# Leaky step of a graph attention layer: the Relu part goes to PSUM in pieces, and the row s1 lies whole in SBUF

### What is the reference?

```python
def reference(x, adj, L0_gnn_W, L0_gnn_b, L1_gnn_W, L1_gnn_a):
    # layer 0: the first 25 neighbours of every node, their features' maximum, one matmul
    h = jnp.maximum(_layernorm(x), 0.0)
    vals, idx = jax.lax.top_k(jnp.where(adj != 0, -arange(N), -inf), 25)
    agg = where(valid, h[idx], -inf).max(axis=2)          # and max(agg, 0) for a degree <= 25
    x = x + relu(concatenate([h, agg]) @ W0 + b0)
    # layer 1
    inp = jnp.maximum(_layernorm(x), 0.0)
    h = inp @ W                                           # (8, 2048, 256)
    s1, s2 = h @ a[:256, 0], h @ a[256:, 0]
    e = jax.nn.leaky_relu(s1[:, :, None] + s2[:, None, :], negative_slope=0.4)
    att = softmax(where(adj > 0, e, -1e20), axis=1)
    return x + gelu(att @ h)
```

### What was edited?

The banks `ps_n` of PSUM (two of 512 fp32) held the upper half of `s1` for all graphs but the last. Now `s1_all` in SBUF holds the whole row, and `ps_n` is used as two buffers for the Relu part. ACT writes it as four activations of 512 (before: one of 2048, into the SBUF tile `lk`), each waiting until DVE has read what the bank held; the first two pieces of an item stand where the whole stood, the last two later in ACT's order: after `hcat` for the item of buffer 1, at the end of the step for that of buffer 0. DVE reads the Relu part from PSUM, waits for each piece, and writes `lk`; it now takes over the waits for `av_done` and for the store of the DRAM half. Items of the last graph keep the old form.

```diff
             def relu_part(i, j, jj, u, drain):
                 act.wait_ge(S["val_ready"], firsts(i) + 1)
+                if i < (NB - 1) * 32:
+                    relu_half(i, j, jj, 0)
+                    return
                 act.wait_ge(S["av_done"], i - 2 if drain else i)
-                act.wait_ge(p_stored[jj], min(firsts(i) // 2, (NB - 1) * PAIRS) * 16)
+                act.wait_ge(p_stored[jj], (NB - 1) * PAIRS * 16)
                 nc.scalar.activation(lk_of(jj, u, drain)[:, :], val[jj][:, :], ACT.Relu, scale=1 - SLOPE,
                                      bias=s2p[:, bass.ds(j, 1)]).then_inc(S["relu_ready"], 1)
+
+            def relu_half(i, j, jj, half):
+
+                for p in range(half * HALF, half * HALF + HALF, PIECE):
+                    k = firsts(i) * (N // PIECE) + p // PIECE
+                    if k >= 2 and k % 4 == 1:
+                        act.wait_ge(S["leaky_ready"], k // 4)
+                    elif k >= 2:
+                        act.wait_ge(S["relu_read"], (k - 2) // 4 * 3 + (k - 2) % 4 + 1)
+                    nc.scalar.activation(ps_n[:, k % 2 * PIECE:(k % 2 + 1) * PIECE], val[jj][:, p:p + PIECE], ACT.Relu,
+                                         scale=1 - SLOPE, bias=s2p[:, bass.ds(j, 1)]).then_inc(S["relu_ready"], 1)
...
                     nc.scalar.copy(hcat[:, :, :], ps_t[:, :].rearrange("p (k n) -> p k n", n=P)).then_inc(S["cat_ready"], 1)
+                if rest and it - 1 < (NB - 1) * 32:
+                    relu_half(it - 1, j1, 1, 1)
                 if fl is not None:
                     flush(fl)
...
                 if n:
                     norm_pair(PAIRS + v, u, xn[u])
+                if start and not drain:
+                    relu_half(it, j, 0, 1)
...
-            def s1_of(i):
-
-                if i >= (NB - 1) * 32:
-                    return s1_all[:, 0:HALF], s1_all[:, HALF:N]
-                return s1_all[:, 0:HALF], ps_n[:, :]
-
...
                     ins = V.tensor_tensor_reduce(out=val[jj][:, p:p + PIECE], in0=off[:, p:p + PIECE],
-                                                 in1=s1_of(i)[p // HALF][:, p % HALF:p % HALF + PIECE], scale=1.0, scalar=-3e38,
+                                                 in1=s1_all[:, p:p + PIECE], scale=1.0, scalar=-3e38,
                                                  op0=ALU.add, op1=ALU.max, accum_out=m_p[:, jj, q:q + 1])
...
             def item_leaky(o, i, jj, u, drain):
 
                 q = lk_of(jj, u, drain)
-                dve.wait_ge(S["relu_ready"], firsts(i) + 1)
+                if i >= (NB - 1) * 32:
+                    dve.wait_ge(S["relu_ready"], (NB - 1) * TILES * (N // PIECE) + firsts(i) - (NB - 1) * TILES + 1)
+                    for p in range(0, N, PIECE):
+                        ins = V.scalar_tensor_tensor(out=q[:, p:p + PIECE], in0=val[jj][:, p:p + PIECE], scalar=SLOPE,
+                                                     in1=q[:, p:p + PIECE], op0=ALU.mult, op1=ALU.add)
+                    ins.then_inc(S["leaky_ready"], 1)
+                    return
+                dve.wait_ge(S["av_done"], i)
+                dve.wait_ge(p_stored[jj], firsts(i) // 2 * 16)
                 for p in range(0, N, PIECE):
+                    k = firsts(i) * (N // PIECE) + p // PIECE
+                    dve.wait_ge(S["relu_ready"], k + 1)
                     ins = V.scalar_tensor_tensor(out=q[:, p:p + PIECE], in0=val[jj][:, p:p + PIECE], scalar=SLOPE,
-                                                 in1=q[:, p:p + PIECE], op0=ALU.mult, op1=ALU.add)
-                ins.then_inc(S["leaky_ready"], 1)
+                                                 in1=ps_n[:, k % 2 * PIECE:(k % 2 + 1) * PIECE], op0=ALU.mult, op1=ALU.add)
+                    ins.then_inc(S["relu_read"] if p + PIECE < N else S["leaky_ready"], 1)
...
-                for h, part in enumerate(s1_of((b - 1) * 32)):
-                    o.mark(V.tensor_copy(part, s1_acc[:, h * HALF:(h + 1) * HALF]))
+                o.mark(V.tensor_copy(s1_all[:, :], s1_acc[:, :]))
...
-                pe.wait_ge(S["val_ready"], (NB - 1) * TILES)
+                pe.wait_ge(S["leaky_ready"], (NB - 1) * TILES)
```

More of the change, by code:

```diff
@@ L173, in graph_layers @@
             "h_done", "h_saved", "h_copied", "s_copied",
-            "blocked_ready", "val_ready", "relu_ready", "leaky_ready", "exp_ready", "hz_ready", "av_done",
+            "blocked_ready", "val_ready", "relu_ready", "relu_read", "leaky_ready", "exp_ready", "hz_ready", "av_done",
             "sweep_done", "gelu_done", "xo_in", "res_ready", "out_stored", "order")}
```

### What does the profiler show before the change?

How to read it: one execution, slowest core, us unless ns; L and a number is a source line. 1 busy time by engine, 2 the same in 40 slices (tenths; PEclk the granted TensorE clock), 3 DMA queues, 4 the chain that set the end, 5 groups by cost and what they waited for, 6 DMA issues and landing times. The chain is left out here.

```text
span 4284.9 us, 43700 instructions
## 1 busy us (share of the span) xinstructions
PE 2678.6 (63%) x13568; PEld 1997.2 (47%) x13568; DVE 3347.2 (78%) x7261; ACT 1963.2 (46%) x2364; POOL 3099.6 (72%) x3205
## 2 busy tenths in 40 slices
PE   2334446666666676566666666666666666666669
PEld 2222235444454554455444544455445445545457
DVE  5666689966898669986799768996689866998655
ACT  4222255632665236643466325553256532664146
POOL 5777777777777777777777777777777777777720
PEclk8555556777777777777777777777777767777779
DMA  6555556666666766666666666667666666666531
GB/s 211 169 158 181 175 183 215 209 221 217 204 214 208 232 214 196 216 219 227 202 217 204 224 214 214 216 198 230 209 213 219 206 220 225 193 214 203 175 109 55
DMA packets 412751, 860.10 MB, mean 201 GB/s; under 512 B 67299, under 2 KB 248422, under 8 KB 396134
## 3 DMA queue, kind: packets, MB, share of 16 engines
q0 software_dynamic: 153600, 419.64, 31.8%
q1 hardware_dynamic: 258918, 437.67, 30.2%
HBM read 714.43 MB, written 142.61 MB: 200 GB/s over the span
## 5 line engine op out<-in xcount | busy, mean ns | idle before, releaser
L411 POOL DMA_INDIRECT gb<-h_table,idx x3200 | 3098.9, 968 | 1012.2 <-issue 962.1
L980 PE MATMUL ps_av<-hz,lk 128*128 128x256 f32 x3712 | 1123.1, 469 | 118.6 <-DVE hz L817 118.6
L730 DVE TENSOR_REDUCE hl<-gb 128x256 f32<-128x3328 f32 x128 | 740.5, 5785 | 401.5 <-DMA gb<-h_table,idx 401.1
L980 PEld LDWEIGHTS ps_av<-hz,lk 128*128 128x128 f32 x3712 | 884.7, 245 | 351.9 <-issue 192.1
L730 DVE TENSOR_REDUCE gb<-gb 128x256 f32<-128x3328 f32 x128 | 748.6, 5848 | 10.5 <-DMA gb<-h_table,idx 10.5
L1035 PE MATMUL ps_l<-cf,hl 128*128 128x128 f32 x512 | 117.5, 373 | 673.9 <-issue 485.2
L1039 PE MATMUL ps_l<-w,hcat 128*128 128x256 f32 x1024 | 455.0, 622 | 86.4 <-ACT hcat L542 86.4
L542 ACT COPY hcat<-ps_l 128x512 f32<-128x512 f32 x128 | 74.9, 585 | 832.3 <-PE ps_l L1035 832.3
L428 ACT ACTIVATE sg<-ps_c 128x1024 bf16<-128x1024 bf16 x256 | 259.9, 1015 | 377.1 <-PE ps_c L956 358.3
L1035 PEld LDWEIGHTS ps_l<-cf,hl 128*128 128x128 f32 x512 | 77.1, 187 | 720.6 <-issue 720.6
L1039 PEld LDWEIGHTS ps_l<-w,hcat 128*128 128x128 f32 x1024 | 307.5, 314 | 194.3 <-ACT hcat L542 130.5
(11 more groups left out here) (130 smaller groups left out, 3634.9 us busy)
## 6 DMA issues: line engine op xcount, KB each, us to landing
ad<-in_adj SPq DMA_DIRECT2D x128, 1024.0 KB
p_rest<-lk SPq DMA_DIRECT2D x112, 512.0 KB, 3.5
lk<-p_rest SPq DMA_DIRECT2D x112, 512.0 KB, 4.1
gb<-h_table,idx POOLq DMA_INDIRECT x3200
edges_t<-stage SPq DMA_DIRECT2D x32, 1024.0 KB, 7.0
edge<-edges_t SPq DMA_DIRECT2D x64, 512.0 KB, 6.7
xl<-in_x SPq DMA_DIRECT2D x128, 128.0 KB, 5.5
hl<-h_table SPq DMA_DIRECT2D x128, 128.0 KB, 5.7
```

The source lines that it names most:

```text
L411: pool.indirect_dma_start(gb[c][:, s + (c > 0), :], None, table[tb], bass.IndirectOffsetOnAxis(idx[u][:, k:k + 1], 0)).then_inc(gathered[c ...
L730: V.tensor_reduce(dst, gb[c][:, :, :].rearrange("p k c -> p c k"), AX.X, ALU.max).then_inc(maxed[c], 1)
L980: ins = T.matmul(accumulator(k), lk_of(jj, u, drain)[:, k * P:(k + 1) * P], hz[jj][:, :], start=False, stop=False)
```

### What were the times without the change?

| what | value |
|---|---|
| time, median of 3 runs | 4294.53 us |
| time of the profiled execution | 4286.7 us |
| its span | 4284.9 us |
| POOL busy | 3099.6 us (72%), 3205 instructions |
| DVE busy | 3347.2 us (78%), 7261 instructions |
| TensorE matmuls busy | 2678.6 us (63%) |
| ACT busy | 1963.2 us (46%), 2364 instructions |
| DMA queues | 860.10 MB, mean 201 GB/s |

### What did the forecast say?

The prediction took GpSimd's gathers to bound the kernel, with the vector engine nearly tied in sweep 0. It summed 22 us less from gathers and 12 us more from the hand-over to 10 us less: 4285 us, range 4258 to 4318.

### What happened to the run time?

The kernel now needs 0.54% less time.

| | before | changed |
|---|---|---|
| time, median of 5 runs | 4294.53 us (4292.38 to 4299.97) | 4274.04 us (4265.65 to 4277.43) |
| ratio, 95% interval | | 0.9946 (0.9934 to 0.9957) |
| span of the profiled execution | 4284.9 us | 4263.8 us |
| gathers, POOL busy | 3098.9 us | 3063.8 us |
| POOL waited for DVE, times | 16.9 us, 39 | 32.6 us, 44 |

Run again beside other kernels, the changed kernel had the ratio 0.9943 (0.9930 to 0.9957), with medians of 4262.07 against 4284.72 us. It is 20 to 25 us faster.

What follows compares the result with a forecast made beforehand.

Steps and rivals of the forecast that it cites:

- GpSimd sets the pace: Whole kernel: 25 gathers at 1.25 us make 31.25 us a step, 4000 us in 128 steps; the rest is start and drain.
- 22 us less from the gathers: Gathers in 56 steps: 0.65 us saved beside leaky, 0.25 us lost beside the value operations, net 0.4 us a step.
- 12 us more from the hand-over: Relu pieces from ACT to DVE: leaky grows from 2.49 to about 2.8 us; up to 17 us reach GpSimd, 12 taken.
- The leaky of buffer 1 is the one that matters: Leaky ahead of the maximum freeing the gather buffer: its longer time, 0.3 us in each of 56 steps, may reach GpSimd.
- ACT's added time is free: Relu part on ACT in four pieces of about 0.585 us: 0.33 us more per item falls in ACT's idle time.

### Why was the prediction right, and where its terms were off?

The medians went from 4294.53 to 4274.04 us, 20 us less (23 us by the ratio, 0.9946), where 10 us less was forecast. The way was right and the mechanism of the gain was right, but the size is twice the forecast. The range, 4258 to 4318 us, would also have held no effect at all.

**Main cause.** The leaky operation of the vector engine adds 0.4 times the value to the Relu part, four pieces of 512 columns for an item. While it ran with both inputs in SBUF, single ones of GpSimd's indirect gathers took up to 1.47 us instead of 0.94; with the Relu part read from PSUM they take 0.95. Time lost by gathers beside the leaky fell from 42.3 to 0.2 us. GpSimd sets the pace, so this is the kernel's time. Two runs show it: with the changed kernel's order and pieces kept, and only the Relu buffers and the upper half of `s1` exchanged between PSUM and SBUF, the ratio was 1.0052 instead of 0.9943 to 0.9946, some 45 us; and the kernel before with one operand of leaky taken from PSUM (the Relu part left out of the result) had 0.9928. The Trainium skill ("SBUF — State Buffer", section "Who interferes with whom") says that a two-input operation with both inputs in SBUF contends with GpSimd's reads; the runs agree. It adds, as an inference, that the making of DMA descriptors isn't held up by it. Here single gathers took 1.32 and 1.38 us instead of 0.95, so for indirect gathers that doesn't hold. What it is that a gather reads, no run shows.

**GpSimd sets the pace: right.** In fourteen profiles with spans from 4238.6 to 4308.2 us, what is left after the gathers' excess time and the wait for the vector engine is 4205 to 4209 us.

**22 us less from the gathers: right in kind, too small.** The gathers became 35.1 us shorter, from 3098.9. Beside the leaky 42 us went (36 us were forecast, 0.65 us in 56 steps). For the value operation, which adds `s1` and now reads it from SBUF in four pieces instead of two, 14 us of longer gathers were charged; it took back 3.2 us (19.8 to 23.0). This is the term that was most mis-sized. The forecast took each further piece in SBUF to draw out gathers, but only gathers that begin in the first 1.1 us of such an operation are: 89 of 104 there, none of the 127 that began beside the later pieces. With `s1` whole in SBUF alone the time didn't change (0.9992). The prediction left out the copy of `s1`, once for each graph: as one copy of 2048 columns into SBUF it drew seven gathers out to 1.56 to 1.86 us, 5.4 us lost against 1.8.

**12 us more from the hand-over: the size was near, the reason was wrong.** GpSimd's wait for the vector engine did rise, by 15.7 us in one profile and 11.2 in another, and the leaky did grow from 2.49 to 2.73 us. But the hand-over alone didn't reach GpSimd: with the buffers exchanged, so that the hand-over stayed (23.8 us of waiting for ACT) and the gathers were long again, GpSimd waited 15.9 us for the vector engine, no more than the 16.9 us of before. When other vector work filled the pause, and the vector engine's wait for ACT fell from 20.1 to 3.3 us, the time stayed (0.9953); and GpSimd's wait rose by 8.1 us in a kernel that has no hand-over, but shorter gathers. So GpSimd arrives sooner at a maximum that isn't taken sooner: a large part of the added wait is gain given back, and how much of it the hand-over adds once the gathers are short isn't settled. The step that failed is the one from "the leaky grows" to "GpSimd waits for it"; that the 12 us came near the measured rise is luck.

**"The leaky of buffer 1 is the one that matters": wrong.** Each step of the first half of a graph has two leaky operations: that of buffer 1 ahead of the maximum that frees the gather buffer, that of buffer 0 at the step's end. An added operation of 0.42 us in each of 56 steps cost 6 us behind the leaky of buffer 1 (not resolved from nothing) and 22 us behind that of buffer 0. Behind buffer 1's the vector engine next waits for TensorE, 23.4 us in those 56 steps, and with three operations added 3.5 us of that wait were left and the time rose by 44 of 71 us. The prediction looked for a path from the arrival of data to the freeing maximum, and didn't see that this path goes through TensorE there in part of the steps. With one operation these waits took up 10 of 24 us, so they explain the cheaper place only in part.

**ACT's added time is free: nothing speaks against it.** It grew by 49.6 us (1963.2 to 2012.8), more than the 37 us forecast. A piece takes 685 ns and not 585; back to back, two take 1.30 us. ACT kept 838.0 us of waiting ahead of `hcat`.

**Open.** The kernel before with leaky reading PSUM may be about 7 us ahead of the changed kernel (0.9928 against 0.9943 to 0.9946), though the intervals overlap. It has neither the hand-over nor the two further SBUF pieces, but neither of these cost anything that could be measured by itself. Nor is it settled why 0.5 us less vector time a step, at either place, brought nothing that the times resolve (0.9945 and 0.9946) though the wait for the vector engine fell by 7 to 14 us in the profiles.

### What carries over to other kernels?

When GpSimd issues indirect DMAs without a pause, look at the duration of single ones beside each vector operation: the mean moved only from 968 to 957 ns, but it was 3200 times 11 ns. If two free PSUM banks can hold one operand of a vector operation, give them to the operation whose collisions cost most, 42 us for leaky against 20 us for the value operation here, and compare placements by swapping buffers under one schedule. Ask which gathers are drawn out and when they begin, not only how many operations read two SBUF tiles: here the later pieces of an unbroken run cost nothing, while a pause of 0.18 us in the run raised the loss beside the leaky from 42.3 to 57.8 us. To learn what vector time at a place is worth, add a known small operation there: the price was 6 us (within the noise of nothing) at one place and 22 us at another for the same 24 us. When a wait seems to hide added work, count it in the steps that have the work: of 337.1 us, only 23.4 lay in them.

### What did the runs show of the hardware?

- A gather's loss beside a two-SBUF-input operation is partial: 0.24 to 0.43 us on 0.946 us in the rows shown, not the length of the operation (0.69 us a piece, 2.49 us for four).
- It depends on when the gather begins. Of 106 gathers that began in the first 1.1 us of a leaky of 2.5 us, 102 took over 1.0 us; of 172 that overlapped it but began before it or later in it, none. With the leaky in two runs of 1.3 us it was 215 of the 218 that began in the first 1.1 us of either.
- The vector operation is not slower for it: a leaky piece took 680 to 690 ns with the Relu part in SBUF or in PSUM, and a value piece 677 to 685 ns in either form.
- A copy of 2048 fp32 columns from SBUF to SBUF took 1.22 us, as long as one of 1024 columns from SBUF to PSUM, and the gather beside it took 1.56 to 1.86 us.
- In two kernels with fewer collisions at the leaky, those beside the value operation cost more: 27.9 us against 19.8 when only leaky was changed, and 31.6 against 23.0 when the pause was filled.
- ACT writes a piece of 512 columns in 685 ns with a bias tile and a scale, while its copy of the same size from PSUM takes 585 ns. Two pieces back to back take 1.30 us, so four keep ACT 0.6 us longer than one activation of 2048 (2.60 against 2.01 us).
